# Layer 0's rolled tile in four loads, and gathers in thirds between GpSimd's products and subtractions

**Profiler page.** The page is one execution under the profiler, slowest core; times in us unless marked ns, Lnnn a source line. Parts: engine busy times, 40 slices in busy tenths (PEclk is TensorE's granted clock), DMA queues, the critical chain, the costliest instruction groups (busy, mean ns, idle before and its releaser), DMA issues.

```text
span 2883.2 us, 27344 instructions
## 1 busy us (share of the span) xinstructions
PE 2582.9 (90%) x7872; PEld 1489.1 (52%) x7872; DVE 2213.1 (77%) x1999; ACT 1100.9 (38%) x1284; POOL 1746.4 (61%) x1262
## 2 busy tenths in 40 slices
PE   0388899989989998989989998999999899999999
PEld 0245555555555555555555555555555555555543
DVE  0467787878878887878878887888888788799960
ACT  0233343433444344434444443444334333444432
POOL 5556676666667667666757766675766666544410
PEclk9989999999999999999999999999999999999999
DMA  6766576787757676876666687766657877676520
GB/s 168 193 165 176 154 227 161 190 183 179 209 155 220 179 195 161 200 192 177 192 203 197 159 202 184 172 180 204 218 159 190 182 174 185 187 224 193 174 58 0
DMA packets 299436, 513.30 MB, mean 178 GB/s; under 512 B 28410, under 2 KB 64239, under 8 KB 299405
## 3 DMA queue, kind: packets, MB, share of 16 engines
q1 hardware_dynamic: 278476, 505.82, 63.1%
q0 software_dynamic: 20928, 7.12, 3.1%
HBM read 489.11 MB, written 32.06 MB: 181 GB/s over the span
## 4 chain that ended last, share of the span: by engine, by line
PE 40%; POOL 22%; DMA 19%; issue 7%; ACT 2%; DVE 2%; SPq 2%; POOLq 0%; ACTq 0%; DVEq 0%
PE z L831 20%; DMA xroll<-x_transposed 19%; POOL emb L425 9%; POOL sprod L456 9%; PE z L797 6%; PE z L799 5%; PE z L798 5%; POOL p_lo L462 4%; DVE p_lo L715 2%; SPq L285 1%; ACT p_hi L581 1%; PE z L854 1%; PE z L928 1%; ACT p_hi L564 1%; PE z L916 0%
## 5 line engine op out<-in xcount | busy, mean ns | idle before, releaser
L831 PE MATMUL z<-prod,w 128*128 128x512 f32 (+1 forms) x2816 | 1361.5, 610 | 0.0
L715 DVE TENSOR_TENSOR p_lo<-sprod,p_hi 128x1024 fp32r<-128x1024 f32 x576 | 705.3, 1224 | 414.3 <-ACT p_hi L581 413.2
L797 PE MATMUL z<-p_hi,w_hi 128*128 128x512 f32 (+1 forms) x1536 | 821.5, 535 | 216.1 <-DVE p_lo L715 182.1
L581 ACT ACTIVATE p_hi<-sprod 128x1024 fp32r<-128x1024 f32 x576 | 587.9, 1021 | 837.6 <-DVE sprod L704 828.9
L831 PEld LDWEIGHTS z<-prod,w 128*128 128x128 f32 (+1 forms) x2816 | 540.2, 195 | 509.7 <-issue 452.9
L704 DVE TENSOR_TENSOR prod<-z,xbc 128x1024 f32<-128x1024 f32 (+1 forms) x704 | 781.5, 1118 | 0.0
L704 DVE TENSOR_TENSOR sprod<-z,xbc 128x1024 f32<-128x1024 f32 x576 | 709.5, 1232 | 63.1 <-ACT z L548 40.4
L425 POOL DMA_INDIRECT emb<-tbl,idx x624 | 595.2, 954 | 213.0 <-issue 171.8
L456 POOL TENSOR_TENSOR sprod<-x,xroll 120x1024 f32<-120x1024 f32 x189 | 450.0, 2381 | 421.8 <-DMA xroll<-x_transposed 416.5
L462 POOL TENSOR_TENSOR p_lo<-sprod,p_hi 120x1024 fp32r<-120x1024 f32 x189 | 449.0, 2376 | 324.3 <-ACT p_hi L564 323.5
L799 PE MATMUL z<-p_hi,w_lo 128*128 128x512 f32 (+1 forms) x1536 | 624.9, 407 | 0.0
(11 more groups left out here) (51 smaller groups left out, 471.0 us busy)
## 6 DMA issues: line engine op xcount, KB each, us to landing
xbc<-x_transposed SPq DMA_DIRECT2D x192, 768.0 KB, 13.7
xroll<-x_transposed SPq DMA_DIRECT2D x64, 1792.0 KB
xbc<-x_transposed SPq DMA_DIRECT2D x192, 512.0 KB, 14.4
xbc<-x_transposed SPq DMA_DIRECT2D x64, 1024.0 KB, 13.3
x_transposed<-xT SPq DMA_DIRECT2D x64, 312.0 KB
xbc<-x_transposed SPq DMA_DIRECT2D x64, 256.0 KB, 15.7
x<-x_transposed SPq DMA_DIRECT2D x192, 80.0 KB
emb<-tbl,idx POOLq DMA_INDIRECT x624
```

The lines of the kernel that those rows point to most:

```text
L581: nc.scalar.activation(p_hi[:, u.buf, :, :], sprod[:, :, :], ACT.Copy).then_inc(hi_ready, 1)
L715: nc.vector.tensor_tensor(p_lo[:, u.buf, :, :], sprod[:, :, :], p_hi[:, u.buf, :, :], ALU.subtract).then_inc(lo_ready, 1)
L797: nc.tensor.matmul(out, w_hi, hi, start=start, stop=False)
L831: last = nc.tensor.matmul(z[:, :], w[n][r, ch - SPLIT_CHUNKS[n], :], prod[r, u.buf, j, :], start=start, stop=stop)
```

**Old kernel.**

- time, median of 3 runs: 2890.38 us (2888.23 to 2895.29)
- profiled execution: 2884.86 us, span 2883.2 us
- TensorE (PE) busy: 2582.9 us, 90%
- VectorE (DVE) busy: 2213.1 us, 77%
- GpSimd (POOL) busy: 1746.4 us, 61%
- ScalarE (ACT) busy: 1100.9 us, 38%
- 1000 to 1500 us: PE busy 461.93 us (1438 matmuls), granted clock 0.97, DMA share 0.71
- 2500 to 2700 us: PE busy 196.56 us (621 matmuls), granted clock 0.99, DMA share 0.67
- GpSimd's last split products of two tiles, 34 steps apart: at 1150.93 and 2560.18 us: 41.4 us a step

**Task.**

```python
e = stack([tbl_f[ids[:, f]] for f in range(39)], axis=1)      # [2048, 39, 16]
x0 = xk = e
for idx, (W, b) in enumerate(params):                          # three layers, 128 maps each
    z = einsum('bhd,bkd,hks->bsd', x0, xk, W) + b[None, :, None]
    z = relu(z)
    if idx != 2:
        xk, out = z[:, :64, :], z[:, 64:, :]                   # half goes on, half goes out
    else:
        out = z
    direct.append(out)
logit = sum(concatenate(direct, axis=1), axis=-1)              # [2048, 256]
h = concatenate([logit, dense_ctx], axis=1)
y = relu(relu(h @ W_top1 + b_top1) @ W_top2 + b_top2) @ W_top3
```

**Modification.** The load of xroll is cut into four, one for each unit (product) of layer 0, with a semaphore each, and a piece is loaded again as soon as its own product has been made. x3 gets two buffers and semaphores of its own. SyncE issues pieces 0 and 1 ahead of the early part of xbc, and pieces 3 and 2 behind it. On GpSimd the gathers of a step, which all stood between the second product and its subtraction, are cut in thirds: one behind each split product. The shares of a block's gathers in its four steps go from 3, 12, 12, 12 to 6, 11, 11, 11; those of the step in which the index buffer turns over stand behind the whole of layer 0, as before. In block 0 the shares stay 0, 7, 16, 16.

```diff
--- before.py
+++ after.py
@@ -115,7 +115,7 @@
         emb = sb("emb", [P, FIELDS, DIM])
         xT = sb("xT", [2 * FIELDS, DIM * P // 2])
 
-        x3 = sb("x3", [P, COLS])
+        x3 = sb("x3", [P, 2, COLS])
         xroll = sb("xroll", [P, C0, COLS])
         xbc = sb("xbc", [P, 2, C1, COLS])
         prod0 = sb("prod0", [P, 1, COLS])
@@ -176,7 +176,8 @@
         direct_read = [sem("direct0_read"), sem("direct1_read")]
         xT_ready = sem("xT_ready")
         xT_saved = sem("xT_saved")
-        l0_in = sem("l0_in")
+        x3_in = [sem("x3_in0"), sem("x3_in1")]
+        unit0_in = [sem(f"unit0_in{k}") for k in range(len(UNITS0))]
         early_in = [sem("early_in0"), sem("early_in1")]
         late_in = [sem("late_in0"), sem("late_in1")]
         sprod0_ready = sem("sprod0_ready")
@@ -209,7 +210,7 @@
 
         block = ctx.enter_context(nc.Block())
 
-        L0_LOADS = U0 + 1
+        X3_LOADS = U0
         EARLY_LOADS = len([*pieces(0, LATE.start), *pieces(LATE.stop, C1)])
         LATE_LOADS = len([*pieces(LATE.start, LATE.stop)])
         XT_HALVES = 2
@@ -279,14 +280,27 @@
         def _(sp):
             row = DIM * P
 
-            def load_l0(i, t):
+            def load_x3(i, t):
 
                 for u in range(U0):
-                    sp.dma_start(x3[u * U0_ROWS:(u + 1) * U0_ROWS, :],
-                                 x_dram[i, 0:U0_ROWS, t * COLS:(t + 1) * COLS]).then_inc(l0_in, 16)
-                first = x_dram[i, 0:1, t * COLS:(t + 1) * COLS]
-                rolled = bass.AP(first.tensor, first.offset, [[row, P], [U0 * row, C0], [1, COLS]])
-                sp.dma_start(xroll[:, :, :], rolled).then_inc(l0_in, 16)
+                    sp.dma_start(x3[u * U0_ROWS:(u + 1) * U0_ROWS, t % 2, :],
+                                 x_dram[i, 0:U0_ROWS, t * COLS:(t + 1) * COLS]).then_inc(x3_in[t % 2], 16)
+
+            def load_unit0(i, t, k):
+
+                _, c, n, _ = UNITS0[k]
+                first = x_dram[i, U0 * c:U0 * c + 1, t * COLS:(t + 1) * COLS]
+                rolled = bass.AP(first.tensor, first.offset, [[row, P], [U0 * row, n], [1, COLS]])
+                sp.dma_start(xroll[:, c:c + n, :], rolled).then_inc(unit0_in[k], 16)
+
+            def refill_units0(g, i, t, units):
+
+                for k in units:
+                    if UNITS0[k][0]:
+                        sp.wait_ge(sprod0_ready, S0 * g + k + 1)
+                    else:
+                        sp.wait_ge(prod0_ready, g + 1)
+                    load_unit0(i + (t + 1) // TILES, (t + 1) % TILES, k)
 
             def load_xbc(i, t, chunks, loaded):
 
@@ -346,16 +360,19 @@
                                          rolled).then_inc(w_in, 16)
             save_rows(0)
             sp.wait_ge(xT_saved, XT_SAVES * 16)
-            load_l0(0, 0)
+            load_x3(0, 0)
+            for k in (0, 3, 1, 2):
+                load_unit0(0, 0, k)
             load_early(0, 0)
-            sp.wait_ge(sprod0_ready, S0)
-            load_l0(0, 1)
             load_late(0, 0)
+            load_x3(0, 1)
+            refill_units0(0, 0, 0, (0, 3, 1, 2))
             sp.wait_ge(w_lo_ready, 3)
             load_early(0, 1)
-            sp.wait_ge(sprod0_ready, 2 * S0)
-            load_l0(0, 2)
+            load_x3(0, 2)
+            refill_units0(1, 0, 1, (0, 1))
             load_late(0, 1)
+            refill_units0(1, 0, 1, (3, 2))
 
             def step(i, t, fetch, last):
                 g = i * TILES + t
@@ -366,13 +383,15 @@
                         save_rows(i + 1)
                     sp.wait_ge(xT_saved, (i + 2) * XT_SAVES * 16)
                 if not (last and t + 3 >= TILES):
-                    sp.wait_ge(sprod0_ready, S0 * (g + 3))
-                    load_l0(i + (t + 3) // TILES, (t + 3) % TILES)
+                    load_x3(i + (t + 3) // TILES, (t + 3) % TILES)
+                    refill_units0(g + 2, i, t + 2, (0, 1))
                 if not (last and t + 2 >= TILES):
                     sp.wait_ge(plain_ready, done(L, g, 0))
                     load_early(i + (t + 2) // TILES, (t + 2) % TILES)
                 if t == 0 and turn(i) == 0 and not last:
                     save_rows(i + 1)
+                if not (last and t + 3 >= TILES):
+                    refill_units0(g + 2, i, t + 2, (3, 2))
                 if not (last and t + 2 >= TILES):
                     sp.wait_ge(plain_ready, done(L, g, 0, 1, 2))
                     load_late(i + (t + 2) // TILES, (t + 2) % TILES)
@@ -449,11 +468,19 @@
 
             LAST_TILE = (d01[:, TILES - 1, :], d2[:, (TILES - 1) % 2, :])
 
-            def layer0(g, t, before_low=None, between=None):
+            def layer0(i, t, rows=(), between=None):
+                g = i * TILES + t
+                rows = list(rows)
+                cut = [(len(rows) * n + 1) // 3 for n in range(4)]
+
+                def gather_third(n):
+                    gather(rows[cut[n]:cut[n + 1]])
 
                 def multiply(out, k, ready):
                     _, c, n, _ = UNITS0[k]
-                    nc.gpsimd.tensor_tensor(out[0:R0, 0:n, :], x3[0:R0, :].unsqueeze(1).to_broadcast([R0, n, COLS]),
+                    pool.wait_ge(unit0_in[k], (g + 1) * 16)
+                    nc.gpsimd.tensor_tensor(out[0:R0, 0:n, :],
+                                            x3[0:R0, t % 2, :].unsqueeze(1).to_broadcast([R0, n, COLS]),
                                             xroll[0:R0, c:c + n, :], ALU.mult).then_inc(ready, 1)
 
                 def subtract_high(k):
@@ -462,20 +489,20 @@
                     nc.gpsimd.tensor_tensor(p0_lo[0:R0, buf0(t, k), :, :], sprod0[0:R0, :, :],
                                             p0_hi[0:R0, buf0(t, k), :, :], ALU.subtract).then_inc(lo0_ready, 1)
 
-                pool.wait_ge(l0_in, (g + 1) * L0_LOADS * 16)
-
+                pool.wait_ge(x3_in[t % 2], (i * (TILES // 2) + t // 2 + 1) * X3_LOADS * 16)
                 pool.wait_ge(lo0_ready, S0 * g)
                 multiply(sprod0, 0, sprod0_ready)
+                gather_third(0)
                 subtract_high(0)
                 pool.wait_ge(lo0_ready, S0 * g + 1)
                 multiply(sprod0, 1, sprod0_ready)
-                if before_low:
-                    before_low()
+                gather_third(1)
                 subtract_high(1)
                 pool.wait_ge(l0_used, N0 * g)
                 multiply(prod0, 3, prod0_ready)
                 pool.wait_ge(lo0_ready, S0 * g + 2)
                 multiply(sprod0, 2, sprod0_ready)
+                gather_third(2)
                 if between:
                     between()
                 subtract_high(2)
@@ -483,11 +510,10 @@
             def body(i, before, fetch, last):
 
 
-                shares = (3, 12, 12, 12) if turn(i) == 0 else (0, 7, 16, 16)
+                shares = (6, 11, 11, 11) if turn(i) == 0 else (0, 7, 16, 16)
                 assert sum(shares) == FIELDS
                 for t in range(TILES):
-                    def fetch_rows():
-                        gather(range(sum(shares[:t]), sum(shares[:t + 1])))
+                    rows = range(sum(shares[:t]), sum(shares[:t + 1]))
 
                     def sums():
                         if t == 0 and before:
@@ -505,14 +531,14 @@
                     if last and t + 2 >= TILES:
                         sums()
                     else:
-                        filler = fetch_rows if fetch and t > turn(i) else None
+                        filler = rows if fetch and t > turn(i) else ()
                         if t == 0 and not before:
-                            filler = lambda: gather(range(BLOCK1[0], BLOCK1[1]))
-                        layer0(i * TILES + t + 2, t + 2, filler, sums)
+                            filler = range(BLOCK1[0], BLOCK1[1])
+                        layer0(i, t + 2, filler, sums)
                     if t == 0 and not before:
                         gather(range(BLOCK1[1], FIELDS))
                     if fetch and t == turn(i):
-                        fetch_rows()
+                        gather(rows)
 
             BLOCK1 = (28, 34)
             pool.wait_ge(idx_in, 16)
@@ -520,7 +546,7 @@
             pool.wait_ge(transposed, XT_HALVES)
             pool.wait_ge(idx_in, 32)
             gather(range(BLOCK1[0]))
-            layer0(1, 1)
+            layer0(0, 1)
 
             body(0, False, True, False)
             with pool.Fori(1, BLOCKS - 2) as i:
@@ -751,7 +777,9 @@
 
                 def multiply0(out, k, ready):
                     _, c, n, _ = UNITS0[k]
-                    nc.vector.tensor_tensor(out[0:R0, 0:n, :], x3[0:R0, :].unsqueeze(1).to_broadcast([R0, n, COLS]),
+                    dve.wait_ge(unit0_in[k], 16)
+                    nc.vector.tensor_tensor(out[0:R0, 0:n, :],
+                                            x3[0:R0, 0, :].unsqueeze(1).to_broadcast([R0, n, COLS]),
                                             xroll[0:R0, c:c + n, :], ALU.mult).then_inc(ready, 1)
 
```

(2 more changed lines are left out.)

**Predicted.** TensorE is busiest (90%), but its steady-stage idle time was traced to GpSimd's wait for the rolled transfer, holding up ScalarE; afterwards GpSimd bounds itself. Sum: 2890 - 190 + 55 - 10 = 2745 us, range 2700 to 2800 us.

**Outcome.** Faster: a run takes 7.1% less time than it did.

The changed kernel takes 2687.14 us (median of 4 runs, 2686.36 to 2688.94) against 2892.11 us of the kernel before: a ratio of 0.9293, 95% interval 0.9277 to 0.9309, or 205 us less. The direction was forecast, the size was not: 2745 us were predicted, and the range ended at 2700 us.

What follows compares the result with a forecast made beforehand.

Steps and rivals of the forecast that it cites:

- the wait for the rolled load reaches the end, and would go: GpSimd's first product waits 416.5 us for the rolled tile; refilling each piece after its product saves some 190 us.
- an unstalled step takes 38.19 us: Gathering stage: 38.19 us a step against a mean of about 41.5, so 3.3 us a step over 58 steps.
- the six gathers at the end of a block's first step: They end 3.8 us later than three; ScalarE waits 6 to 7 us, costing 3 to 5 us, 14 times, about 55.
- four gathers between a product and its subtraction: On GpSimd they take 5 us, at 1.25 us each, and fit in steps with 11 gathers.
- Start-up: Block 0 with its sixteen gathers and the first load: perhaps 10 us of gain.
- The rival: Refills behind SyncE's xbc waits land late, gathers add 5 us in part of the steps: about 2920 us; slower: chance 0.04.

**Why the size was missed.**

**The main cause, as the runs show it.** Before the change GpSimd could not begin a tile's first product of layer 0 before all 1792 KB of the rolled tile had landed, though that product needs 512 KB of them. ScalarE, which works in order, stood 476.1 us in all at layer 0's products, about 327 us of it at a tile's first and 126 us at its third. With one transfer 12.1 us passed from issue to product in the step looked at; with four transfers issued at the same late point it was 5.3 us, and that alone took the kernel from 2822 to 2659 us. That the change also issues the pieces early, each right behind its own product, brought 11 us more (2648 us). A second buffer for x3 and its loads out of the way brought 66 us (2888 to 2822 us). The gathers in thirds, tried alone with one load, took away 168 us by another way: the third product ended earlier, and the one load was issued 4 to 6 us earlier with it, counted from ScalarE's read of the last layer's result. So the stall shrinks when the first product's data arrive sooner, by a smaller first piece or by an earlier issue; the four pieces were enough by themselves.

**That the wait for the rolled load reaches the end, and would go: right.** GpSimd's wait for it fell from 416.5 to 19.3 us, and the share of DMA in the chain from 19% to 0%. The reason given was the early refill of each piece. It was not needed: late refills in four pieces came within 11 us. The Trainium skill, page "Perfetto Trace Analysis", section "DMA Optimizations", says that splitting DMAs into smaller chunks may allow some to start sooner, and that it may let the whole task complete sooner if the DMA engines are generally idle. The trace agrees with the first half, 5.3 us in place of 12.1 us. The kernel got faster though the engines were far from idle, at a DMA share of 0.74 with one load and 0.77 with four (1000 to 1500 us).

**That an unstalled step takes 38.19 us: wrong, and this is the step that failed.** The prediction took its floor from one step of 38.19 us in which ScalarE had waited 3.75 us, against a mean of 41.5 us, and so a gain of 3.3 us a step, 190 us over 58 steps. That step was the first of its block. Such steps lost nothing before the change (thirteen of them took 38.14 to 38.20 us each, the 39 others 42.77 us in the mean), and they carry eight transposes on TensorE, 0.87 us that the others do not have. Every other step takes 37.26 us once nothing stalls, with TensorE busy for all of it. With the shares of the gathers put back, the mean of a block is (38.13 + 3 x 37.26) / 4 = 37.48 us, so the term is 58 x (41.5 - 37.48) = 233 us, not 190. The row of the trace was read rightly, and the step was the wrong one to stand for the rest. The last blocks of the kernel before would have shown it. There ScalarE's reads of z2, the last layer's result, one a step, stand 37.26 and 37.25 us apart, beside other steps of 38.70 and 38.79 us:

```profile
2551.79 0.69 ACT L628 ACTIVATE d<-z,bias 128x512 f32<-128x512 f32 x1 [2.44 <-PE z L831]
...
2589.05 0.69 ACT L628 ACTIVATE d<-z,bias 128x512 f32<-128x512 f32 x1 [2.07 <-PE z L831]
...
2626.30 0.69 ACT L628 ACTIVATE d<-z,bias 128x512 f32<-128x512 f32 x1 [2.07 <-PE z L831]
```

**That the six gathers at the end of a block's first step give back 3 to 5 us, 14 times, about 55 us: right in kind, 8 us too much.** ScalarE waited 6.63 us there, where 6 to 7 us were forecast. The step took 40.73 or about 42.3 us in place of 38.13 us, 3.6 us more in the mean, and it came thirteen times: only blocks 1 to 13 gather in these shares. With the shares put back to 3, 12, 12, 12 and nothing else changed, the kernel took 2639.7 us: the shares cost 47 us.

**That four gathers between a product and its subtraction fit in the other steps: right.** Those steps took 37.25 to 37.31 us after the change. With the shares of before, the thirds made the kernel no slower, 2639.7 us against 2648.1 us with all gathers in one stretch; the 8 us come from block 0, and the steps behind it are the same in both.

**Start-up: about right.** ScalarE's first read of z2 comes at 199.44 us in place of 208.40 us, 9 us of the forecast 10.

With the measured terms the sum is 2892 - 233 + 47 - 9 = 2697 us, against 2687 us measured. The 10 us left lie in the mean step: from ScalarE's first read of z2 to the one 58 steps on (2626.30 us) it was 41.69 us, not 41.5, and that is 11 us over 58 steps.

**The rival, that late refills behind the waits for xbc and the gathers ahead of the first subtraction would bring 2920 us: it did not come.** In the changed kernel GpSimd waited 19.3 us in all for the rolled tile, and pieces issued as late as the one load before, though with all gathers in one stretch, still gave 2659 us.

**What to carry to other kernels.**

Ask of a load not when all of it is there but when the first consumer can begin: a transfer cut at its consumers' borders, with a semaphore each, took most of a stall away here without being issued earlier and without moving a byte less (2822 to 2659 us). Take the floor of a repeated step from several of its kinds, and check what extra work the fastest-looking one carries, before a gain is multiplied by the number of steps. When a stall is one loop of waits, several edits each seem to bring nearly all of it (168 us and 239 us here, 248 us together with the old shares), so they are measured singly before they are shipped together; one piece of this package cost 47 us.

**What the runs showed of the hardware that was not expected.**

- The same 6.63 us wait of ScalarE cost a step 2.6 us in some blocks and 4.2 us in others (40.73 and 42.3 us against 38.13 us). In the long one TensorE's granted clock was at 0.50 from 1125 to 1128 us, and the matmuls on the split products followed one another every 0.43 us; in the short one, from 1277 to 1283 us, it stayed at 1.00 and they followed every 0.23 us, after an idle gap of the same modelled length, 2.34 us. The Trainium skill, page "TensorE: Matmul & The Clock Gate", section "Part 1: The HAM clock gate", says that the idle state is half rate, that activity releases it, and that the point of the change varies from run to run. The trace agrees on the half rate, and shows that within one run the same gap is followed by the lower level in one block and not in another.
- A wait of ScalarE of up to 3.9 us at a tile's first product cost nothing in a block's first step: with 2.86 us (the shares put back) that step took 38.13 us, and in the kernel before, with 3.89 us, 38.14 us.
- Three loads of 80 KB in front of one of 1792 KB, with the order of issue that goes with them, were worth 66 us of 2888 us. In the steps shown the issue began 1.1 us earlier without them, and the product stood 0.5 us closer to it (12.05 us in place of 12.57 us).
